# Re-timing the expert steps that ride along a top-k attention loop

### Which function is being tuned?

```python
scores = jnp.einsum('bhqd,bhkd->bhqk', q, k) / np.sqrt(hd)
vals, idx = jax.lax.top_k(scores, 16)
sparse = jnp.zeros_like(flat_scores).at[rows, idx].set(vals)
out = jnp.einsum('bhqk,bhkd->bhqd', jax.nn.softmax(sparse, axis=-1), v)
...
h = gelu(jnp.einsum('ecd,edf->ecf', x[tok], W1) + b1[:, None, :])   # tanh form
out_e = jnp.einsum('ecf,efd->ecd', h, W2) + b2[:, None, :]
out = jnp.zeros_like(x).at[tok.reshape(-1)].add((out_e * w[..., None]).reshape(-1, d))
```

### Which lines change?

The Square of the gelu is taken on ScalarE from the same ring buffer (`square` uses the two halves of `qr`, `summed` now lies in `qf`). The Tanh of slot s is done in slot s + 1, ahead of the exponential of chunk 4. The one-hot rows are made in halves of 512 columns, in slots 3 to 6. All of GpSimd's expert steps stand ahead of the division. W2 and the scatter are each a slot later, and the last `add_up` falls into the next turn.

```diff
-        MOE_SLOT = {0: 0, 1: 1, 3: 2, 4: 3, 5: 4, 6: 5}
+        MOE_SLOT = {0: 0, 1: 1, 4: 2, 5: 3, 6: 4, 7: 5}
...
             def curve(g, f2):
                 wait(pool, s_moc, g * MOE_STEPS + f2 + 1)
-                if f2 == 1:
-                    wait(pool, s_bent, g * 2 + 1)
-                pool.tensor_tensor(poly, pre[:, f2, :], pre[:, f2, :], ALU.mult)
+                pool.tensor_scalar(square[:, f2, :], square[:, f2, :], CUBIC, 1.0, ALU.mult, ALU.add)
                 pool.drain()
-                pool.tensor_scalar(poly, poly, CUBIC, 1.0, ALU.mult, ALU.add)
-                pool.drain()
-                pool.tensor_tensor(poly, poly, pre[:, f2, :], ALU.mult).then_inc(s_poly, 1)
+                pool.tensor_tensor(square[:, f2, :], square[:, f2, :], pre[:, f2, :], ALU.mult).then_inc(s_poly, 1)
...
-            def places(g, c):
+            def places(g, c, h):
...
-                pool.tensor_scalar(hot[:, c, :], iota[:, :], at_w[:, 0:1], at_w[:, 1:2], ALU.is_equal, ALU.mult) \
+                half = slice(h * CH, (h + 1) * CH)
+                pool.tensor_scalar(hot[:, c, half], iota[:, half], at_w[:, 0:1], at_w[:, 1:2], ALU.is_equal, ALU.mult) \
                     .then_inc(s_hot, 1)
...
                         lagged(3, numerators, (s - 3) % SLOTS)
-                        if s == 3 and not last:
-                            gelu(g, 1)
                         lagged(2, unchosen, 4)
                         lagged(2, unchosen, 5)
-                        lagged(3, divide, g, s, 3)
-                        values()
+                        if s == 0 and not first:
+                            add_up(g - 1, 1)
                         if s == 1 and not last:
                             curve(g, 0)
                         if s == 2 and not last:
                             gelu(g, 0)
                             curve(g, 1)
+                        if s == 3 and not last:
+                            gelu(g, 1)
                         if s in (3, 4) and not last:
-                            places(g, s - 3)
-                        if s in (6, 7) and not last:
-                            add_up(g, s - 6)
+                            places(g, s - 3, 0)
+                        if s in (5, 6) and not last:
+                            places(g, s - 5, 1)
+                        if s == 7 and not last:
+                            add_up(g, 0)
+                        lagged(3, divide, g, s, 3)
+                        values()
                         lagged(2, unchosen, 6)
...
                         if not isinstance(g, int) or g >= 1:
-                            wait(act, s_hT, g * 2 + m - 1)
+                            wait(act, s_added, g * 2 + m - 1)
...
-                            n = act.activation(pre[:, m, f * CAP:(f + 1) * CAP], src[:, f * CAP:(f + 1) * CAP],
-                                               ACT.Identity, bias=b1_sb[:, col])
+                            part = slice(f * CAP, (f + 1) * CAP)
+                            act.activation(pre[:, m, part], src[:, part], ACT.Identity, bias=b1_sb[:, col])
+                            n = act.activation(square[:, m, part], src[:, part], ACT.Square, bias=b1_sb[:, col])
                         n.then_inc(s_moc, 1)
...
                 def bend(g, f2):
                     wait(act, s_poly, g * 2 + f2 + 1)
-                    if f2 == 1:
-                        wait(act, s_hT, g * 2 + 1)
-                    act.activation(bent, poly, ACT.Tanh, scale=BEND).then_inc(s_bent, 1)
+                    act.activation(square[:, f2, :], square[:, f2, :], ACT.Tanh, scale=BEND).then_inc(s_bent, 1)
...
                         lagged(3, copy_result)
+                        if s in (2, 3) and not last:
+                            bend(g, s - 2)
                         lagged(2, exps, 4)
...
-                        if s in (1, 2) and not last:
-                            bend(g, s - 1)
...
                     if m == 4:
                         wait(pe, s_moc, g * MOE_STEPS + 4)
-                        wait(pe, s_hot, g * 2 + 2)
+                        wait(pe, s_hot, g * 4 + 2)
+                    if m == 5:
+                        wait(pe, s_hot, g * 4 + 4)
```

More of the change, by code:

```diff
@@ L172, in build @@
         W2b = yT[:, 1, :].rearrange("p (c d) -> p c d", c=FFC)
-        pre, poly, bent = qf, qr[:, 0, :], qr[:, 1, :]
-        summed = qr
+        pre, square = qf, qr
+        summed = qf
         hT = wout[:, SRC:SRC + FFC * CAP].rearrange("p (f c) -> p f c", f=FFC)
@@ L454, in curve @@
                 wait(pool, s_moc, g * MOE_STEPS + f2 + 1)
-                if f2 == 1:
-                    wait(pool, s_bent, g * 2 + 1)
-                pool.tensor_tensor(poly, pre[:, f2, :], pre[:, f2, :], ALU.mult)
+                pool.tensor_scalar(square[:, f2, :], square[:, f2, :], CUBIC, 1.0, ALU.mult, ALU.add)
                 pool.drain()
-                pool.tensor_scalar(poly, poly, CUBIC, 1.0, ALU.mult, ALU.add)
-                pool.drain()
-                pool.tensor_tensor(poly, poly, pre[:, f2, :], ALU.mult).then_inc(s_poly, 1)
+                pool.tensor_tensor(square[:, f2, :], square[:, f2, :], pre[:, f2, :], ALU.mult).then_inc(s_poly, 1)
             def gelu(g, f2):
                 wait(pool, s_bent, g * 2 + f2 + 1)
-                pool.tensor_scalar(bent, bent, 1.0, 0.5, ALU.add, ALU.mult)
+                pool.tensor_scalar(square[:, f2, :], square[:, f2, :], 1.0, 0.5, ALU.add, ALU.mult)
                 pool.drain()
-                pool.tensor_tensor(hT[:, 2 * f2:2 * f2 + 2, :].rearrange("p f c -> p (f c)"), bent, pre[:, f2, :],
-                                   ALU.mult).then_inc(s_hT, 1)
-            def places(g, c):
+                pool.tensor_tensor(hT[:, 2 * f2:2 * f2 + 2, :].rearrange("p f c -> p (f c)"), square[:, f2, :],
+                                   pre[:, f2, :], ALU.mult).then_inc(s_hT, 1)
+            def places(g, c, h):
                 col = slice(2 * g + c, 2 * g + c + 1) if isinstance(g, int) else bass.ds(g * 2 + c, 1)
@@ L484, in add_up @@
                 wait(pool, s_moc, g * MOE_STEPS + h + 5)
+                pool.drain()
                 half = ffn_out[:, h * CH:(h + 1) * CH]
```

### What did one profiled run look like?

The page is one execution under the profiler, slowest core; times in us unless marked ns, Lnnn a source line. Parts: engine busy times, 40 slices in busy tenths (PEclk is TensorE's granted clock), DMA queues, the critical chain, the costliest instruction groups (busy, mean ns, idle before and its releaser), DMA issues.

```text
span 1647.3 us, 34009 instructions
## 1 busy us (share of the span) xinstructions
PE 1420.7 (86%) x9254; PEld 602.2 (37%) x9254; DVE 1300.3 (79%) x1614; ACT 1070.0 (65%) x2150; POOL 830.0 (50%) x2195
## 2 busy tenths in 40 slices
PE   4489889889879889888888988986789999999998
PEld 2234333334334333334343333333233333333333
DVE  7899989889888888897988987836687777777772
ACT  4166766666666666676666766664357777777775
POOL 6576676576577567567657657650121111111110
PEclk9599989899889889998989988998689999999999
DMA  4200000000000000000000000001200000000000
GB/s 119 80 14 9 22 15 9 10 28 8 10 16 21 10 15 17 15 15 15 17 16 15 9 23 1 1 1 39 75 15 23 22 21 21 21 21 21 21 7 26
DMA packets 26759, 35.70 MB, mean 22 GB/s; under 512 B 4161, under 2 KB 12513, under 8 KB 26594
## 3 DMA queue, kind: packets, MB, share of 16 engines
q1 hardware_dynamic: 25570, 32.61, 6.1%
q0 software_dynamic: 1024, 1.12, 0.3%
HBM read 25.86 MB, written 7.86 MB: 20 GB/s over the span
## 4 chain that ended last, share of the span: by engine, by line
PE 56%; issue 18%; ACT 7%; DVE 7%; POOL 6%; POOLq 5%; DVEq 0%; DMA 0%; ACTq 0%
PE ring L1088 12%; PE pv L1111 11%; PE pv L1120 6%; PE S L1063 6%; PE S L1064 5%; DVE R L864 3%; PE ring L1095 3%; PE ring L1098 3%; ACT E L682 3%; PE pv L1131 2%; PE ring L1166 2%; POOLq L458 1%; ACT u L675 1%; POOL u L541 1%; ACT ot L699 1%
## 5 line engine op out<-in xcount | busy, mean ns | idle before, releaser
L682 ACT ACTIVATE E<-ring 128x512 f32<-128x512 f32 x1024 | 578.9, 610 | 254.4 <-PE ring L1098 221.9
L1088 PE MATMUL ring<-Qop,Kop 99*128 99x512 bf16 x1024 | 388.9, 401 | 57.9 <-ACT Qop L688 28.1
L852 DVE MAX8 top<-S 128x8 f32<-128x1024 f32 x256 | 313.8, 1226 | 131.5 <-PE S L1064 131.3
L854 DVE TENSOR_REDUCE rowmax<-S 128x1 f32<-128x1024 f32 x256 | 310.9, 1217 | 132.3 <-PE S L1064 132.1
L541 POOL TENSOR_SCALAR u<-u 128x512 bf16<-128x512 bf16 x512 | 303.8, 615 | 94.6 <-PE ring L1098 94.1
L675 ACT ACTIVATE u<-ring 128x512 bf16<-128x512 f32 x512 | 307.1, 601 | 45.6 <-PE ring L1088 45.6
L864 DVE MATCH_REPLACE8 R<-top,S 128x1024 f32<-128x1024 f32 x256 | 311.0, 1215 | 0.0
L858 DVE MAX8 top<-R 128x8 f32<-128x1024 f32 x256 | 309.5, 1209 | 0.0
L1111 PE MATMUL pv<-E,Vst 128*32 128x512 f32 x2048 | 279.4, 618 | 0.8 <-ACT E L682 0.7
L1063 PE MATMUL S<-Kop,Qop 72*128 72x512 bf16 x512 | 205.7, 402 | 35.4 <-DVE R L864 22.6
L1088 PEld LDWEIGHTS ring<-Qop,Kop 99*128 99x128 bf16 x1024 | 102.8, 105 | 358.1 <-ACT E L682 198.6
(11 more groups left out here) (183 smaller groups left out, 1353.5 us busy)
## 6 DMA issues: line engine op xcount, KB each, us to landing
Qop<-q_d SPq DMA_DIRECT2D x64, 144.0 KB
Kop<-k_d SPq DMA_DIRECT2D x192, 48.0 KB
yT<-in_L_ffn_W_dram SPq DMA_DIRECT2D x16, 256.0 KB, 3.7
q_d<-parts_q SPq DMA_DIRECT2D x12, 256.0 KB, 3.2
k_d<-parts_k SPq DMA_DIRECT2D x4, 768.0 KB, 5.4
out_dram<-x_sb SPq DMA_DIRECT2D x4, 256.0 KB, 2.7
xn_d<-xn SPq DMA_DIRECT2D x1, 512.0 KB, 3.3
wg<-ffn_combine_weights_dram,idx POOLq DMA_INDIRECT x16, 3.4
```

Source lines behind the costliest of these rows:

```text
L682: act.activation(E[:, par, kc, :], ring[kc % 3][:, :], ACT.Exp).then_inc(s_E[l], 1)
L852: dve.max(top[:, par, t, 0:8], S[t % 2][:, :]).then_inc(s_m1[l], 1)
L854: dve.tensor_reduce(rowmax[:, par, t:t + 1], S[t % 2][:, :], AX_X, ALU.max).then_inc(s_m2[l], 1)
L1088: pe.matmul(ring[kc % 3][:, :], Kop[k][b][0:KROWS, kc * P:(kc + 1) * P], Qop[k][b][0:KROWS, half * CH:(half + 1) * CH], start=True, stop=True,
```

### How fast was the old version?

| | |
|---|---|
| median of three runs | 1643.19 us (1640.76 to 1646.29) |
| profiled execution: time, span | 1649.51 us, 1647.3 us |
| busy over the span: PE, DVE, ACT, POOL | 86%, 79%, 65%, 50% |
| mean granted clock of TensorE | 0.924 |
| granted clock, 605 to 610, 610 to 615, 615 to 620, 620 to 625 us | 1.00, 0.65, 0.50, 0.83 |
| longest wait of DVE L852 for PE's scores L1064, 500 to 900 us | 5.0 us; 55.5 us in 42 waits |
| waits of POOL L566 (the division) for DVE's reciprocal, same stretch | 51.1 us in 24 waits, the longest 3.9 us |
| one `hot` of 128 x 1024 on POOL (L479) | 3801 ns |
| one 128 x 512 product of `curve` on POOL (L457) | 1040 ns |

### What happened to the run time?

Change in run time: -3.7%.

| | before | changed |
|---|---|---|
| median time | 1644.17 us (1640.76 to 1646.29, 4 runs) | 1583.81 us (1580.47 to 1586.66, 4 runs) |
| ratio | | 0.9634, 95% interval 0.9608 to 0.966 |
| span, mean granted clock | 1647.3 us, 0.924 | 1578.3 us, 0.953 |
| granted clock, 150 to 1000 us | 0.92 | 0.97 |
| DVE waits for PE's scores, 100 to 1190 us | 127.5 us in 98 | 64.0 us in 64 |

The account below looks back on a forecast made before the run. VectorE was taken as the floor of a slot, TensorE close behind. The sum 1643 - 58 + 8 - 2 gave about 1591 us, put at 1595 for slots still catching a low clock, range 1570 to 1626.

Parts of the forecast that it names:

- two long slots: First layer's attention: slots of 16.64 and 20.00 us both fall to 14.7 us, 7.2 us a turn, 58 us over eight turns.
- one chain: Both long slots: GpSimd's late polynomial holds ScalarE's Tanh, the copy of sums stands behind it, TensorE idles 3.79 us.
- the moved scatter: Scatter only moves to slots 6 and 7, the last before the loop's turn; no separate price.
- the halved one-hot rows: Two more small column copies twice a turn, but a shorter 3.8 us block delaying clamps in slots 3 and 4; 2 us gained.
- the square on ScalarE: Two more passes in slots 0 and 1, about 0.84 us each time; charged 0.5 us a slot, 8 us in all.
- The strongest way to a slower kernel: Slots 0 and 1 and the loop's turn: half-clock stretches cost 72 us against 62 gained, giving 1653 us; slower 0.06.

### Why was the prediction right, and where it was not?

The forecast was 1595 us in a range of 1570 to 1626, and 1583.81 us was measured against 1644.17 us. The time is in the range and the direction is right; several terms of the sum and half of the cause were not. That the time came within 11 us of the forecast is in part luck: the later W2, which had no price, was alone worth 33 us.

**The main cause.** The expert's steps made TensorE stand still in the middle of slots 2 and 3, and most of these waits were followed by a stretch at the lower clock, so that the two slots took 1.8 and 5.0 us more than in the changed kernel. Slots 4 to 6 took another 3.0 us more together; whole one-hot rows alone bring 2.8 us of that back. From 180 to 1010 us of the kernel before, TensorE waited 1.4 to 4.2 us for ScalarE's copy `ot` in 14 places, and with 11 of them the clock fell, within 5 us of their end. With the three waits of 1.4 us it did not, and slot 2 then took 15.6 us, against 16.5 to 16.7 us in the turns with a wait of 1.9 us and the lower clock. The changed kernel kept the full clock through slots 1 to 7 of the turn looked at:

```profile
core 0: us, PE busy (x) PEld busy (x) DVE busy (x) ACT busy (x) POOL busy (x), PEclk, DMA share, GB/s
550.00:655.00 105.00, 94.36 (x694) 40.82 (x693) 100.44 (x124) 78.35 (x158) 77.18 (x197) 1.00 0.05 17
```

Its mean granted clock from 150 to 1000 us rose from 0.92 to 0.97. The part that matters most is GpSimd's order. With its steps put back behind the division, and all else as changed, the kernel took 1632.11 us, so 48 of the 60 us were gone.

**What held.** The prediction read two long slots, 16.64 and 20.00 us, off one turn and took both down to 14.7 us, 7.2 us a turn. Over six turns the two fell by 6.9 us, from 16.11 and 18.99 us to 14.29 and 13.96 us. The turn it read was a little worse than the mean, and the slots fell lower than the 14.7 us it took for undisturbed: 13.89 us is VectorE's floor.

**The step that failed: one chain instead of two.** The prediction laid the two long slots to one chain: GpSimd's polynomial comes late, the Tanh waits for it, and ScalarE's copy of the sums stands behind the Tanh. It took the Tanh's new place to end that, and GpSimd's new order for work put into a waiting time. With the Tanh alone moved, the kernel before took 1628.05 us against 1645.0 us, 17 us less and not 58. TensorE then waited up to 1.8 us for GpSimd's clamps, which stood behind 5 us of expert steps. It was a second chain under the first, straight from GpSimd to TensorE, and only GpSimd's order takes it away. With that order alone moved, the kernel before took 1617.74 us, 27 us less: the order is worth more than the Tanh's place. Neither alone gives the gain.

**A term left out: W2 a slot later.** The prediction named the moved scatter and put no price on the product with W2, the expert's second matrix. With W2 alone put back, the changed kernel took 1617.03 us, 33 us more: TensorE waited 2.40 us for gelu's last product, and the gap between reciprocals that follows was 19.79 us instead of 13.89 us. GpSimd's new order makes that product later, since two clamps of 1.19 us together now come before it, and W2's later slot takes the whole wait away. Where the other 1.2 us of it come from was not separated.

**A term too small: the halved one-hot rows.** The prediction took 2 us in all as their gain. With whole rows the changed kernel took 1605.6 us, 22 us more, through the same wait for the clamps, 2.15 us in one place. In slots 4 to 6 the whole rows bring back 2.8 us of the 3.0 us a turn that the change gained there.

**A term too large: the square on ScalarE.** 8 us were charged and none shows. Its two passes take 475 ns each. In the 400 us from 500 to 900 us, TensorE's weight loads waited 5.2 us in six waits for ScalarE's last pass, where it was 5.0 us in six before, and the gap that ends in slot 1, behind the first square, went from 15.04 to 14.81 us. The Trainium skill, page "ScalarE: Activation LUTs", section "What ACT_TABLE_LOAD costs", gives an activation with a column as bias about 280 ns plus 0.833 ns an element, an estimate of 493 ns for 256 elements; the trace agrees within 4%. The square back on GpSimd was not tried, so what it is worth there that a product of 1.04 us left GpSimd's part of the chain stays open.

**The loop's turn.** The strongest way to a slower kernel was to be a low clock at new places, the loop's turn among them. There a loss came in small: the gap of slot 0 grew from 17.92 to 19.04 us. TensorE's own wait at the turn did not grow; it is 2.4 to 3.1 us before and 2.5 to 2.9 us in the changed kernel, and the lower clock follows six of six waits there before and five of six now. All five kernels with the later scatter and the later last `add_up` have 19.0 to 19.4 us there, the three without them 17.6 to 17.9 us. No run separates these two, so which of them it is stays open. The prediction set 62 us of gain against this case, where its own terms, 58 and 2 us, give 60.

The four parts do not add up. Undoing one costs 48, 33, 22 or 12 us (the last is the Tanh put back, 1595.66 us), 115 us in all for a gain of 60. In the four traces one wait that came back, often with the lower clock behind it, was enough to spoil a slot that the other parts had mended; that this alone explains the excess was not shown. The last of the four is the least certain: 0.9689 (0.9653 to 0.9724) against 0.9634 (0.9608 to 0.966) is a touch of two intervals, and the slots show it better, 1.5 us a turn.

### What carries over to other kernels?

When a wait ends a chain, look at what the engine would have waited for next: here GpSimd's clamps stood right behind ScalarE's Tanh, and mending one of them gave 17 or 27 of 60 us. Work that rides along a pipeline belongs in the place where its engine waits anyway, in short pieces (whole one-hot rows of 3.8 us cost 22 us), and its consumer a slot later where its input is only just ready (here 33 us). Price such waits by what follows on TensorE: a wait of 1.2 us cost 3.3 us of a slot in the mean where the lower clock came with it.

### What did the runs show of the hardware?

- A wait of 1.16 us of TensorE, in a stretch in which it was busy for 3.44 of 5 us, was followed by a granted clock of 0.50 for 5 us, the 1.2 GHz level, while waits of 0.40 and 0.43 us in the changed kernel left it at 1.00. Longer waits were not always followed by it. The clock fell after 7 of 14 waits of 0.91 us (the Tanh put back), after 12 of 14 waits of 1.13 to 1.24 us (GpSimd's steps behind the division), and after none of three waits of 1.4 us in the kernel before. The Trainium skill, page "TensorE: Matmul & The Clock Gate", section "Why this matters for your kernels", warns of gaps between bursts of matmuls because the clock falls back to the lower level; the traces agree that it can fall after a gap, here after waits of 0.91 and 1.16 us too.
- The same wait with and without the lower clock gives its price: with GpSimd's steps behind the division, a wait of 1.23 us made a slot of 15.12 us where the clock stayed at 1.00 and of 16.1 to 17.3 us where it fell.
- GpSimd's compare-and-scale with two column operands took 2.10 us for 512 columns and 3.81 us for 1024, while its clamp on 512 columns of bf16 takes 0.61 us. Halving the rows costs 0.4 us more in the compares of a pair, and two more small copies of 0.2 us each, and still gained.
